# Graph attention stage of a four-layer GNN: the order of work inside a tick rewritten on TensorE, ScalarE and VectorE

## The chip, the cores and the metric

The kernel runs on one core of one Trainium2 chip. The metric is the device time of one launch in microseconds, as the median of several runs. Everything is in float32, with integer index tables; only flags are bf16.

## What is computed

`x` is a table of 50000 nodes by 96 features. There are 50000 edges, sorted by destination, each with a source, a destination, a weight and 96 attributes. Four graph layers follow one another, and each is added to its input and layer-normalised. The change is in the second one, attention over edges with 8 heads of 12 features:

```
x1 = layernorm(x + L0(x))
score = exp(clip(sum_head(K(x1)[src] * Q(x1)[dst] / sqrt(12) * E), -5, 5))
wV = segment_sum(V(x1)[src] * score, dst);  Z = segment_sum(score, dst)
x2 = layernorm(x1 + wV / (Z + 1e-6))
```

The bias is part of each product (a row of ones under the 96 feature rows). E was already made and stored by an earlier stage.

## The kernel before

The work is cut into 98 groups of 512 edges or nodes and goes through seven stages, A to G, one after the other. Each stage is a loop over ticks (`ticks`). In tick n every engine runs the steps of several groups: `at(k)` is the step for group n-k, so that `at(0)` belongs to the newest group and `at(6)` to the oldest. Within a tick an engine does the steps in the order in which `phase_d` of that engine writes them, in order and without overtaking, and engines meet only through semaphores. `.of(st)` waits for all parts of a signal of group `st`, `.of(st, 1)` for its first part, and `st.back(n)` is the group n ticks older, whose buffer is used again. Nothing else plans the order.

Stage D is the attention. With the names of its signals, a group passes through these steps. The line numbers are those of the kernel before.

- SyncE loads source indices, own rows, edge products (`e_c`) and flags; GpSimd gathers the source rows with 4 indirect DMAs (L722).
- TensorE at(0): `turn` of the own rows into bank 1 (`own_turned`) and of the source rows into bank 0 (`src_turned`), 4 transposes each (L332).
- ScalarE at(0): copy of bank 0 to `xs_c` (`src_cols`, L1237).
- VectorE at(1): backward scan over bank 1 into `xf_c` (`filled`, L1472, tile `deep_cols`): the own row of each destination is spread over its edges.
- TensorE at(1): K product into bank 2 (`k_done`) and Q product into bank 3 (`q_done`), both L350. Here the wait before K was for both parts of `score` of the group before.
- VectorE at(2): score 1 = bank 2 times E (L1632, first part of `score`), score 2 = that times bank 3 (L1647, second part).
- TensorE at(3): sum over heads (bank 5, `sum_done`) and V product (bank 4, `v_done`).
- ScalarE at(3): clip and exp (L1224, L1227, `exped`). VectorE at(3): message (L1655, `msg`) and its backward scan (L1472, tile `heads`, `scanned`).
- TensorE at(4): 4 transposes of the scanned sums (L1025, bank 6) and `turn_back` of `xf_c` (L337, bank 7), then `y_turned`. ScalarE at(4): copy of Z (L1244, `z_kept`).
- VectorE at(5): reciprocal (L1624), division (L1640) and addition of x1 (L1651), the three parts of `divided`; statistics (L358) and their aggregation (L370) for the layer norm.
- ScalarE at(5): `ln_root`, Ln and Exp of the variance (L377, L379). VectorE at(6): four Newton steps of `ln_newton` (L389, L392, L395, L401). ScalarE at(6): the norm is applied (L416), at(7): the store is issued (L1085).

TensorE's order in a tick was sum, V, K, Q, own turn, source turn, turning back. VectorE's was Newton 0, fill scan, Newton 1, reciprocal, Newton 2, score 1, Newton 3, division, score 2, addition, message, statistics, message scan, aggregation. The fill scan also waits for `y_turned` of the group whose slot of `xf_c` it overwrites, four groups older: in VectorE's tick n+1 that is what TensorE turned back at the end of its tick n.

Of the kernel before, what the change touches and what calls it, by code (L numbers as in the profile page):

```python
# [23 lines left out]
T = 4  # L24
# [9 lines left out]
DEPTH = 4  # L34
# [103 lines left out]
def gnn_kernel(nc, a, out):  # L138
# [48 lines left out]
    with ExitStack() as ctx:  # L187
# [160 lines left out]
        def times_cols(pe, bank, cols, weight):  # L348

            return pe.matmul(psum[bank][0:weight.shape[1], :], weight, cols, start=True, stop=True)  # L350
# [515 lines left out]
        def _(pe):  # L866
# [128 lines left out]
            def phase_d(at):  # L995
                if st := at(3):
                    pe.wait_ge(*sd["score"].of(st))
                    if old := st.back(1):
                        pe.wait_ge(*sd["exped"].of(old))
                    times_cols(pe, 5, sc_c[0:D, st.s2], head_sum[:, :]).then_inc(sd["sum_done"].sem, 1)  # L1000
                    if old := st.back(1):
                        pe.wait_ge(*sd["msg"].of(old))
                    times_cols(pe, 4, xs_c[:, st.s], w["L1_gnn_Wv"][:, :]).then_inc(sd["v_done"].sem, 1)
                if st := at(1):
                    pe.wait_ge(*sd["src_cols"].of(st))
                    if old := st.back(1):
                        pe.wait_ge(*sd["score"].of(old))
                    times_cols(pe, 2, xs_c[:, st.s], w["L1_gnn_Wk"][:, :]).then_inc(sd["k_done"].sem, 1)
                    pe.wait_ge(*sd["filled"].of(st))
                    times_cols(pe, 3, xf_c[:, st.s], w["L1_gnn_Wq"][:, :]).then_inc(sd["q_done"].sem, 1)  # L1010
                if st := at(0):
                    pe.wait_ge(*sd["x_in"].of(st))
                    if old := st.back(1):
                        pe.wait_ge(*sd["filled"].of(old))
                    turn(pe, 1, xo[:, st.s]).then_inc(sd["own_turned"].sem, 1)
                    pe.wait_ge(*sd["src_in"].of(st))
                    if old := st.back(1):
                        pe.wait_ge(*sd["src_cols"].of(old))
                    turn(pe, 0, xs[:, st.s]).then_inc(sd["src_turned"].sem, 1)
                if st := at(4):  # L1020
                    pe.wait_ge(*sd["scanned"].of(st))
                    if old := st.back(1):
                        pe.wait_ge(*sd["divided"].of(old))
                    for t in range(T):
                        pe.transpose(attn_rows(6)[:, t, :], lanes(wv_c[0:DZ, st.s2])[:, :, t], ident[0:DZ, 0:DZ])  # L1025
                    turn_back(pe, 7, xf_c[0:D, st.s]).then_inc(sd["y_turned"].sem, 1)

            ticks(pe, NG, 4, phase_d)

# [49 lines left out]
        def _(act):  # L1079
# [137 lines left out]
            def phase_d(at):  # L1217
                if st := at(7):
                    store(st, sd["x2_stored"], sd["ln1_act"], flat(x2[:, st.s2]), x2_t, NG - 1 - st.g)
                if st := at(3):  # L1220
                    act.wait_ge(*sd["sum_done"].of(st))
                    if old := st.back(2):
                        act.wait_ge(*sd["msg"].of(old))
                    act.activation(ex_c[0:DZ, st.s2], psum[5][0:DZ, :], ACT.Relu, bias=five[0:DZ, 0:1])\  # L1224
                        .then_inc(sd["exped"].sem, 1)
                    act.wait_ge(*sd["exped"].of(st, 1))
                    act.activation(ex_c[0:DZ, st.s2], ex_c[0:DZ, st.s2], ACT.Exp, bias=five[0:DZ, 1:2])\  # L1227
                        .then_inc(sd["exped"].sem, 1)
                if st := at(6):
                    if old := st.back(2):  # L1230
                        act.wait_ge(*sd["x2_stored"].of(old))
                    ln_apply_act(act, sd, 1, st, y_r[:, st.s2], x2[:, st.s2])
                if st := at(0):
                    act.wait_ge(*sd["src_turned"].of(st))
                    if old := st.back(DEPTH):
                        act.wait_ge(*sd["v_done"].of(old))
                    act.activation(xs_c[0:D, st.s], psum[0][0:D, :], ACT.Copy).then_inc(sd["src_cols"].sem, 1)  # L1237
                if st := at(5):
                    ln_root(act, sd, 1, st)
                if st := at(4):  # L1240
                    act.wait_ge(*sd["y_turned"].of(st))
                    if old := st.back(2):
                        act.wait_ge(*sd["divided"].of(old))
                    act.activation(z_r[:, st.s2, 0], attn_rows(6)[:, :, D:DZ], ACT.Copy, bias=1e-6)\  # L1244
                        .then_inc(sd["z_kept"].sem, 1)

            ticks(act, NG, 7, phase_d)


# [65 lines left out]
        def _(dve):  # L1315
# [291 lines left out]
            def phase_d(at):  # L1607
                norm, last, sums, score, fill = at(6), at(5), at(3), at(2), at(1)
                q = sd["divided"]
                if st := norm:  # L1610
                    ln_newton(dve, sd, 1, st, 0)
                if st := fill:

                    dve.wait_ge(*sd["meta_in"].of(st))
                    dve.wait_ge(*sd["own_turned"].of(st))
                    old = st.back(DEPTH)
                    if old:
                        dve.wait_ge(*sd["q_done"].of(old))
                    scan(sd, st, "filled", xf_c, lambda q: q.s, psum[1][0:D, :], True, old and sd["y_turned"].of(old))
                if st := norm:  # L1620
                    ln_newton(dve, sd, 1, st, 1)
                if st := last:
                    dve.wait_ge(*sd["z_kept"].of(st))
                    dve.reciprocal(z_r[:, st.s2, 1], z_r[:, st.s2, 0]).then_inc(q.sem, 1)  # L1624
                if st := norm:
                    ln_newton(dve, sd, 1, st, 2)
                if st := score:
                    dve.wait_ge(*sd["edge_in"].of(st))
                    dve.wait_ge(*sd["k_done"].of(st))
                    if old := st.back(2):  # L1630
                        dve.wait_ge(*sd["scanned"].of(old))
                    dve.tensor_tensor(sc_c[0:D, st.s2], psum[2][0:D, :], e_c[0:D, st.s], ALU.mult)\  # L1632
                        .then_inc(sd["score"].sem, 1)
                if st := norm:
                    ln_newton(dve, sd, 1, st, 3)
                if st := last:
                    dve.wait_ge(*q.of(st, 1))
                    if old := st.back(2):
                        dve.wait_ge(*sd["ln1_act"].of(old))
                    dve.tensor_tensor(y_r[:, st.s2].rearrange("p t (h c) -> p t h c", c=HD),  # L1640
                                      attn_rows(6)[:, :, 0:D].rearrange("p t (h c) -> p t h c", c=HD),
                                      z_r[:, st.s2, 1].unsqueeze(3).to_broadcast([P, T, HEADS, HD]), ALU.mult)\
                        .then_inc(q.sem, 1)
                if st := score:
                    dve.wait_ge(*sd["score"].of(st, 1))
                    dve.wait_ge(*sd["q_done"].of(st))
                    dve.tensor_tensor(sc_c[0:D, st.s2], sc_c[0:D, st.s2], psum[3][0:D, :], ALU.mult)\  # L1647
                        .then_inc(sd["score"].sem, 1)
                if st := last:
                    dve.wait_ge(*q.of(st, 2))  # L1650
                    dve.tensor_tensor(y_r[:, st.s2], y_r[:, st.s2], rows_of(7), ALU.add).then_inc(q.sem, 1)  # L1651
                if st := sums:
                    dve.wait_ge(*sd["exped"].of(st))
                    dve.wait_ge(*sd["v_done"].of(st))
                    dve.scalar_tensor_tensor(sc_c[0:DZ, st.s2], ex_c[0:DZ, st.s2], math.exp(5.0), psum[4][0:DZ, :],  # L1655
                                             ALU.min, ALU.mult).then_inc(sd["msg"].sem, 1)
                if st := last:
                    dve.wait_ge(*q.of(st))
                    ln_stats(dve, sd, 1, st, y_r[:, st.s2])
                if st := sums:  # L1660
                    dve.wait_ge(*sd["msg"].of(st))
                    old = st.back(2)
                    scan(sd, st, "scanned", wv_c, s2, sc_c[0:DZ, st.s2], True, old and sd["y_turned"].of(old), DZ)
                if st := last:
                    ln_aggr(dve, sd, 1, st)
# [121 lines left out]
```

## Time and profile before

| | before |
|---|---|
| median of 3 runs | 5260.32 us |
| lowest and highest | 5243.93 and 5261.24 us |
| the profiled execution | 5253.58 us |
| its span in the profile | 5252.0 us |
| stage D in that span, from its first to its last score 2 | 2304.8 to 3123.4 us |
| VectorE busy over the span | 3088.7 us, 59% |
| TensorE busy over the span | 3013.8 us, 57% |
| GpSimd busy over the span | 3653.8 us, 70% |
| mean granted clock of TensorE | 0.663 of full |

The shares are means over seven stages that different engines bound, so that stage D must be read by itself. In the profile a group of instructions is named by line, engine and the tiles that it writes and reads. A matmul of float32 appears as two records of 256 columns where the output has 512. Records of the same engine overlap a little: the start of the next one tells how long a step holds the engine, the record's own length includes its tail.

### The profile page before, as it was taken

The numbers are of one execution on the slowest core, as the hardware profiler recorded it, in microseconds if no ns is written. First come the engines' busy times: TensorE is split into PE (matmuls) and PEld (weight loads), VectorE is DVE, ScalarE is ACT, GpSimd is POOL, SyncE is SP. The second block draws the span as 40 slices with busy tenths as digits, with TensorE's granted clock in tenths as the row PEclk, the third lists the DMA queues.
The fourth block names the chain that finished last, engine by engine and source line by source line (L and its number), as shares of the span: only waits on it lengthen the run. The fifth ranks groups of instructions, "written<-read, shape, count | busy, mean of one in ns | idle before, by whom it ended". The sixth has DMA issues, their size and how long they took to land.

```text
span 5252.0 us, 93071 instructions
## 1 busy us (share of the span) xinstructions
PE 3013.8 (57%) x13532; PEld 2231.1 (42%) x13532; DVE 3088.7 (59%) x12803; ACT 2333.9 (44%) x6469; POOL 3653.8 (70%) x3549
## 2 busy tenths in 40 slices
PE   0787677888788677767777767777333311111111
PEld 0776656666666455533434435554222211111111
DVE  2566545555555688868787776777555534444444
ACT  0555445555556466644444444445455512121211
POOL 0777777777776777765555527776777777777777
PEclk9768656555666777778888887777555555555555
DMA  9777766666666888854443425554666633333332
GB/s 40 186 193 198 184 161 182 184 179 184 179 184 166 210 231 231 235 138 110 106 108 104 106 82 124 133 133 126 160 174 176 171 87 81 84 79 81 76 77 54
DMA packets 1041662, 748.29 MB, mean 142 GB/s; under 512 B 607016, under 2 KB 976282, under 8 KB 1041454
## 3 DMA queue, kind: packets, MB, share of 16 engines
q1 hardware_dynamic: 880078, 523.05, 39.6%
q0 software_dynamic: 119168, 166.62, 15.9%
q10 hardware_dynamic: 42336, 57.82, 3.0%
q14 instruction: 62, 0.51, 0.0%
q8 instruction: 18, 0.29, 0.0%
HBM read 442.39 MB, written 313.23 MB: 144 GB/s over the span
## 4 chain that ended last, share of the span: by engine, by line
issue 31%; POOL 30%; PE 16%; DMA 8%; DVE 7%; ACT 3%; SPq 3%; POOLq 2%; DVEq 1%; ACTq 0%
POOL deep_rows L722 9%; POOL src_rows L722 7%; PE bank L350 7%; POOL wide_rows L722 7%; PE bank L332 5%; POOL out_dram L728 5%; PE bank L344 3%; DMA deep_rows<-x_t,srcs 3%; POOL node_t L728 2%; DVE cols L1472 2%; SPq L468 1%; DMA srcs<-source 1%; DMA node_t<-meta 1%; DVE heads L1647 1%; ACT rows L416 1%
## 5 line engine op out<-in xcount | busy, mean ns | idle before, releaser
L722 POOL DMA_INDIRECT deep_rows<-x_t,srcs x1176 | 1241.1, 1055 | 686.7 <-DMA srcs<-source 359.0
L332 PE MATMUL bank<-ident,deep_rows 128*96 128x128 f32 x3136 | 681.4, 370 | 1314.3 <-DMA deep_rows<-mean_t,srcs 859.2
L416 ACT ACTIVATE rows<-rows,ln_s 128x96 f32<-128x96 f32 x1960 | 753.4, 455 | 933.6 <-DVE ln_s L401 922.0
L332 PEld LDWEIGHTS bank<-ident,deep_rows 128*96 128x96 f32 x3136 | 502.2, 174 | 1479.4 <-DMA deep_rows<-mean_t,srcs 670.9
L1472 DVE TENSOR_TENSOR_SCAN cols<-flag,cols,bank 96x512 f32<-96x512 bf16 x485 | 616.1, 1270 | 733.8 <-PE bank L332 683.6
L344 PE MATMUL bank<-L_gnn_W,cols 96*128 96x96 f32 (+1 forms) x3136 | 613.1, 368 | 207.9 <-DVE cols L1472 132.3
L344 PEld LDWEIGHTS bank<-L_gnn_W,cols 96*128 96x128 f32 (+1 forms) x3136 | 563.7, 274 | 355.8 <-ACT cols L1268 145.3
L728 POOL DMA_INDIRECT node_t<-meta x392 | 388.6, 991 | 236.9 <-DMA meta<-meta_t 123.3
L722 POOL DMA_INDIRECT deep_rows<-h_t,srcs x392 | 427.3, 1090 | 155.0 <-issue 111.9
L722 POOL DMA_INDIRECT deep_rows<-mean_t,srcs x392 | 400.5, 1022 | 135.7 <-issue 118.5
L332 PE MATMUL bank<-ident,rows 128*96 128x128 f32 x1568 | 365.1, 378 | 219.5 <-ACT rows L1161 119.7
L722 POOL DMA_INDIRECT src_rows<-node_t,meta x392 | 393.5, 1004 | 130.2 <-issue 119.1
L722 POOL DMA_INDIRECT wide_rows<-node_t,meta x392 | 399.1, 1018 | 119.5 <-issue 119.5
L728 POOL DMA_INDIRECT out_dram<-rows,meta x392 | 390.8, 997 | 125.2 <-issue 118.8
L332 PEld LDWEIGHTS bank<-ident,rows 128*96 128x96 f32 x1568 | 251.6, 177 | 473.0 <-DVE rows L1460 201.9
L344 PE MATMUL bank<-L_gnn_W_loop,cols 97*128 97x96 f32 x2352 | 439.5, 351 | 2.9 <-ACT cols L1122 2.0
L344 PEld LDWEIGHTS bank<-L_gnn_W_loop,cols 97*128 97x128 f32 x2352 | 430.3, 273 | 5.7 <-ACT cols L1122 2.5
L358 DVE BATCH_NORM_STATS2 ln_st<-rows 128x6 f32<-128x96 f32 x2352 | 428.5, 244 | 7.0
L1460 DVE TENSOR_TENSOR rows<-src_rows,meta 128x384 f32<-128x384 f32 x98 | 55.1, 562 | 509.3 <-issue 286.7
L416 ACT ACTIVATE deep_rows<-deep_rows,ln_s 128x96 f32<-128x96 f32 x392 | 151.1, 456 | 439.3 <-DVE ln_s L401 434.4
L370 DVE BATCH_NORM_AGGREGATE ln_mv<-ln_st 128x2 f32<-128x6 f32 x3136 | 291.6, 154 | 77.9 <-DVE ln_st L358 72.5
L377 ACT ACTIVATE ln_s<-ln_mv,eps_col 128x4 f32<-128x4 f32 x784 | 226.2, 288 | 231.2 <-DVE ln_mv L370 223.2
(158 smaller groups left out, 5227.5 us busy)
## 6 DMA issues: line engine op xcount, KB each, us to landing
deep_rows<-x_t SPq DMA_DIRECT2D x490, 192.0 KB
x_t<-rows SPq DMA_DIRECT2D x294, 192.0 KB
node_t<-wide_rows SPq DMA_DIRECT2D x98, 388.0 KB
h_t<-rows SPq DMA_DIRECT2D x196, 192.0 KB, 2.7
x_t<-rows ACTq DMA_DIRECT2D x196, 192.0 KB, 3.3
flag<-flags_b SPq DMA_DIRECT2D x294, 96.0 KB
flag<-flags_f SPq DMA_DIRECT2D x196, 96.0 KB
x_own<-wide_rows SPq DMA_DIRECT2D x98, 192.0 KB
```

Source lines behind the costliest of these rows:

```text
L332: last = pe.transpose(order(psum[bank][0:D, :])[:, :, t], rows[:, t, :], ident[:, :])
L344: last = pe.matmul(rows_of(bank)[:, t, :], lanes(cols)[:, :, t], weight, start=(i == 0), stop=(i == len(products) - 1))
L350: return pe.matmul(psum[bank][0:weight.shape[1], :], weight, cols, start=True, stop=True)
L358: last = dve.bn_stats(ln_tiles[n - 1][0][:, st.s2, t, :], y[:, t, :])
L370: last = dve.bn_aggr(mv[:, st.s2, t, :], stats[:, st.s2, t, :])
L377: act.activation(sc[:, st.s2, 1, :], mv[:, st.s2, :, 1], ACT.Ln, bias=eps_col[:, 0:1]).then_inc(ac.sem, 1)
L416: last = act.activation(result[:, t, :], y[:, t, :], ACT.Identity, bias=sc[:, st.s2, 6, t:t + 1], scale=sc[:, st.s2, 5, t:t + 1])
L468: sp.dma_start(tile[0:D, 0:D], a[n]).then_inc(s_weights, 16)
L722: pool.indirect_dma_start(out=tile, out_offset=None, in_=table, in_offset=bass.IndirectOffsetOnAxis(ap=index, axis=0), bounds_check=table. ...
L728: pool.indirect_dma_start(out=table, out_offset=bass.IndirectOffsetOnAxis(ap=index, axis=0), in_=tile, in_offset=None, bounds_check=scale ...
L1460: dve.tensor_tensor(result[:, st.s2], rows, weight, ALU.mult).then_inc(s["weighted"].sem, 1)
L1472: dve.tensor_tensor_scan(order(result[0:rows, slot(st), :]), order(flag[0:rows, st.s, :]), order(data), initial=initial, op0=ALU.mult, op1 ...
```

## The change

TensorE: K waits only for score 1 of the group before, and the wait for score 2 stands ahead of Q. The at(4) block moves from the end of the tick to between Q and the own turn, and within it the filled tile is turned back first, the scanned sums after it. ScalarE: the root of the norm is taken one tick later (at(6) in place of at(5)) and ahead of the clip; the copy of Z stands between the norm's application and the copy of the source columns. VectorE: the Newton steps stand after score 1, after the division, after score 2 and after the addition. No instruction is added or taken away, apart from one more wait; no tile, bank or DMA is changed.

```diff
 (TensorE, phase_d, at(1))
-                        pe.wait_ge(*sd["score"].of(old))
+                        pe.wait_ge(*sd["score"].of(old, 1))
                     times_cols(pe, 2, xs_c[:, st.s], w["L1_gnn_Wk"][:, :]).then_inc(sd["k_done"].sem, 1)
                     pe.wait_ge(*sd["filled"].of(st))
+                    if old := st.back(1):
+                        pe.wait_ge(*sd["score"].of(old))
                     times_cols(pe, 3, xf_c[:, st.s], w["L1_gnn_Wq"][:, :]).then_inc(sd["q_done"].sem, 1)
+                if st := at(4):
+                    pe.wait_ge(*sd["scanned"].of(st))
+                    if old := st.back(1):
+                        pe.wait_ge(*sd["divided"].of(old))
+                    turn_back(pe, 7, xf_c[0:D, st.s])
+                    for t in range(T):
+                        last = pe.transpose(attn_rows(6)[:, t, :], lanes(wv_c[0:DZ, st.s2])[:, :, t],
+                                            ident[0:DZ, 0:DZ])
+                    last.then_inc(sd["y_turned"].sem, 1)
                 if st := at(0):
...
-                if st := at(4):
-                    pe.wait_ge(*sd["scanned"].of(st))
-                    if old := st.back(1):
-                        pe.wait_ge(*sd["divided"].of(old))
-                    for t in range(T):
-                        pe.transpose(attn_rows(6)[:, t, :], lanes(wv_c[0:DZ, st.s2])[:, :, t], ident[0:DZ, 0:DZ])
-                    turn_back(pe, 7, xf_c[0:D, st.s]).then_inc(sd["y_turned"].sem, 1)
 (ScalarE, phase_d)
                     store(st, sd["x2_stored"], sd["ln1_act"], flat(x2[:, st.s2]), x2_t, NG - 1 - st.g)
+                if st := at(6):
+                    ln_root(act, sd, 1, st)
                 if st := at(3):
...
                     ln_apply_act(act, sd, 1, st, y_r[:, st.s2], x2[:, st.s2])
+                if st := at(4):
+                    act.wait_ge(*sd["y_turned"].of(st))
...
                 if st := at(0):
...
-                if st := at(5):
-                    ln_root(act, sd, 1, st)
-                if st := at(4):
...
 (VectorE, phase_d: the calls of ln_newton, in the new order of the large operations)
-                    ln_newton(dve, sd, 1, st, 0)        before the fill scan
-                    ln_newton(dve, sd, 1, st, 1)        before the reciprocal
-                    ln_newton(dve, sd, 1, st, 2)        before score 1
-                    ln_newton(dve, sd, 1, st, 3)        before the division
+                    ln_newton(dve, sd, 1, st, 0)        before the division
+                    ln_newton(dve, sd, 1, st, 1)        before score 2
+                    ln_newton(dve, sd, 1, st, 2)        before the addition
+                    ln_newton(dve, sd, 1, st, 3)        before the message
```

## Rows read from the trace of the kernel before

**Rows 1.** Tile heads: score 2, with count, durations min/median/max, first and last start.

```profile
L1647 DVE TENSOR_TENSOR heads<-heads,bank x98: 668/672/684, 2304.8 to 3123.4; 96x512 f32<-96x512 f32 x98
```

**Rows 2.** Windows: stage D, a full-clock tick, a slower tick; busy us, clock, DMA share, GB/s.

```profile
core 0: us, PE busy (x) PEld busy (x) DVE busy (x) ACT busy (x) POOL busy (x), PEclk, DMA share, GB/s
...
2304.80:3123.40 818.60, 603.50 (x2303) 333.14 (x2304) 642.66 (x1895) 384.65 (x944) 441.70 (x380) 0.88 0.40 105
...
2349.61:2357.13 7.52, 5.25 (x24) 2.79 (x24) 6.71 (x21) 4.01 (x11) 6.00 (x6) 1.00 0.41 103
3014.00:3024.30 10.30, 8.59 (x25) 4.78 (x25) 6.67 (x21) 4.13 (x11) 4.85 (x6) 0.67 0.34 91
```

**Rows 3.** Waits, 2340 to 3120 us: total us, times, longest.

```profile
POOL deep_rows L722 <- DMA srcs<-source: 248.8, 84, 6.2
PE bank L350 <- DVE heads L1647: 209.4, 92, 2.7
DVE ln_s L389 <- ACT ln_s L379: 142.8, 90, 3.4
```

**Rows 4.** Timeline, TensorE over a tick at full clock: start, us, [idle before].

```profile
2349.61 1.10 PE L350 MATMUL bank<-deep_cols,L_gnn_Wk 97*96 97x512 f32 x2 [2.26 <-DVE heads L1647]
...
2350.55 1.02 PE L350 MATMUL bank<-deep_cols,L_gnn_Wq 97*96 97x512 f32 x2
...
2351.41 1.04 PE L332 MATMUL bank<-ident,deep_rows 128*96 128x128 f32 x8
...
2352.28 0.52 PE L1025 MATMUL bank<-ident,heads 104*128 104x104 f32 x4
...
2352.64 0.50 PE L337 MATMUL bank<-ident,deep_cols 96*128 96x96 f32 x4
...
2352.97 1.03 PE L350 MATMUL bank<-heads,head_sum 96*104 96x512 f32 x2
...
2353.84 1.02 PE L350 MATMUL bank<-deep_cols,L_gnn_Wv 97*104 97x512 f32 x2
...
2357.13 1.10 PE L350 MATMUL bank<-deep_cols,L_gnn_Wk 97*96 97x512 f32 x2 [2.27 <-DVE heads L1647]
```

**Rows 5.** The same timeline, ScalarE's root and VectorE's tick behind it.

```profile
2352.37 0.35 DVE L370 BATCH_NORM_AGGREGATE ln_mv<-ln_st 128x2 f32<-128x6 f32 x4
...
2352.98 0.28 ACT L377 ACTIVATE ln_s<-ln_mv,eps_col 128x4 f32<-128x4 f32 x1
2353.29 0.20 ACT L379 ACTIVATE ln_s<-ln_s 128x4 f32<-128x4 f32 x1
...
2353.53 0.24 DVE L389 SCALAR_TENSOR_TENSOR ln_s<-ln_mv,ln_s 128x4 f32<-128x4 f32 x1 [0.81 <-ACT ln_s L379]
...
2353.74 1.27 DVE L1472 TENSOR_TENSOR_SCAN deep_cols<-flag,deep_cols,bank 96x512 f32<-96x512 bf16 x1
...
2355.00 0.34 DVE L1624 RECIPROCAL z_rows<-z_rows 128x32 f32<-128x32 f32 x1
...
2355.28 0.67 DVE L1632 TENSOR_TENSOR heads<-bank,deep_cols 96x512 f32<-96x512 f32 x1
...
2355.94 0.54 DVE L1640 TENSOR_TENSOR rows<-bank,z_rows 128x384 f32<-128x384 f32 x1
...
2356.41 0.67 DVE L1647 TENSOR_TENSOR heads<-heads,bank 96x512 f32<-96x512 f32 x1
2357.00 0.54 DVE L1651 TENSOR_TENSOR rows<-rows,bank 128x384 f32<-128x384 f32 x1
```

**Rows 6.** Timeline, TensorE in a tick that begins at the half clock.

```profile
3013.69 2.02 PE L350 MATMUL bank<-deep_cols,L_gnn_Wk 97*96 97x512 f32 x2 [1.72 <-DVE heads L1647]
3015.50 1.92 PE L350 MATMUL bank<-deep_cols,L_gnn_Wq 97*96 97x512 f32 x2
```

**Rows 7.** Timeline, a gather of GpSimd and the scan that runs beside it.

```profile
2351.19 1.26 DVE L1472 TENSOR_TENSOR_SCAN heads<-flag,heads 104x512 f32<-104x512 bf16 x1
2351.23 2.04 POOL L722 DMA_INDIRECT deep_rows<-x_t,srcs  x1 [0.30 <-issue]
```

**Rows 8.** Tile srcs: GpSimd's gathers, 2340 to 3090 us, ns min/median/max.

```profile
L722 POOL DMA_INDIRECT deep_rows<-x_t,srcs x355: 998/1004/2412, 2339.7 to 3087.7; - x178
```

More of the change, by code:

```diff
@@ L1232, in phase_d @@
                     ln_apply_act(act, sd, 1, st, y_r[:, st.s2], x2[:, st.s2])
[L1233 to L1237, printed above, removed]
-                if st := at(5):
-                    ln_root(act, sd, 1, st)
                 if st := at(4):
@@ L1245, in phase_d @@
                         .then_inc(sd["z_kept"].sem, 1)
+                if st := at(0):
+                    act.wait_ge(*sd["src_turned"].of(st))
+                    if old := st.back(DEPTH):
+                        act.wait_ge(*sd["v_done"].of(old))
+                    act.activation(xs_c[0:D, st.s], psum[0][0:D, :], ACT.Copy).then_inc(sd["src_cols"].sem, 1)
             ticks(act, NG, 7, phase_d)
@@ L1609, in phase_d @@
                 q = sd["divided"]
-                if st := norm:
-                    ln_newton(dve, sd, 1, st, 0)
                 if st := fill:
@@ L1619, in phase_d @@
                     scan(sd, st, "filled", xf_c, lambda q: q.s, psum[1][0:D, :], True, old and sd["y_turned"].of(old))
-                if st := norm:
-                    ln_newton(dve, sd, 1, st, 1)
                 if st := last:
@@ L1624, in phase_d @@
                     dve.reciprocal(z_r[:, st.s2, 1], z_r[:, st.s2, 0]).then_inc(q.sem, 1)
-                if st := norm:
-                    ln_newton(dve, sd, 1, st, 2)
                 if st := score:
@@ L1634, in phase_d @@
                 if st := norm:
-                    ln_newton(dve, sd, 1, st, 3)
+                    ln_newton(dve, sd, 1, st, 0)
                 if st := last:
@@ L1643, in phase_d @@
                         .then_inc(q.sem, 1)
+                if st := norm:
+                    ln_newton(dve, sd, 1, st, 1)
                 if st := score:
@@ L1648, in phase_d @@
                         .then_inc(sd["score"].sem, 1)
+                if st := norm:
+                    ln_newton(dve, sd, 1, st, 2)
                 if st := last:
@@ L1651, in phase_d @@
                     dve.tensor_tensor(y_r[:, st.s2], y_r[:, st.s2], rows_of(7), ALU.add).then_inc(q.sem, 1)
+                if st := norm:
+                    ln_newton(dve, sd, 1, st, 3)
                 if st := sums:
```

## The prediction

> **What bounds the kernel now.** I first looked up the tiles that only stage D uses, to find its place in the span. Score 2 runs 98 times, first at 2304.8 and last at 3123.4 us, so 97 ticks take 818.6 us, 8.44 us each [rows 1]. All other stages keep their instructions and order and take what they took; the change can move only these 819 us (and some us of ramp at either end).
>
> The windows show that no engine is full there: in 818.6 us VectorE is busy 642.7, TensorE 603.5, ScalarE 384.7, GpSimd 441.7, and the DMA engines 0.40 [rows 2]. A stage with nobody full is bound by a loop of waits, so the list of waits comes next. Two waits return once in every tick: K of TensorE for score 2 of VectorE, 209.4 us over 92 times, and Newton 0 of VectorE for the root of ScalarE, 142.8 us over 90 times [rows 3]. GpSimd waits longer in total, 248.8 us, but for its next indices, which SyncE loads only when buffers come free: it is ahead of the others and paced by them.
>
> The timeline of one tick gives the loop. Score 2 starts at 2356.41 and K at 2357.13, 0.72 later [rows 4, 5]. TensorE then runs without a gap K (0.94 from start to start), Q (0.86), the two turns (0.87), the transposes of the sums (0.36) and the turning back (0.33) [rows 4], and only then may the fill scan begin, as it waits for `y_turned`. From the fill scan to score 2 are 2.67 us (2353.74 to 2356.41) [rows 5]. At full clock this loop is 0.72 + 0.94 + 0.86 + 0.87 + 0.36 + 0.33 + 2.67 = 6.75, and yet the tick took 7.52 [rows 2]. The rest is the second loop: aggregation ends at 2352.72, the root runs from 2352.98 to 2353.49, Newton 0 starts at 2353.53, after 0.81 us of idle VectorE, and the fill scan stands behind it [rows 5]. So at full clock VectorE is the bound: 6.71 us of work [rows 2] and 0.81 of waiting for the root.
>
> Not every tick is at full clock (2.4 GHz). The mean of the stage is 0.88 [rows 2], which is 24% of the time at the half level (1.2 GHz). K takes 1.81 us from start to start there (3013.69 to 3015.50) against 0.94 [rows 4, 6], and such a tick took 10.30 us with VectorE busy for only 6.67 [rows 2]. In those ticks TensorE's part of the loop is the bound. What TensorE did before the clock fell: it sat idle 2.26 us of each 7.52 in one piece, ahead of K [rows 4].
>
> **The change, part by part.** No operation is added, so that each part moves a wait.
>
> 1. Root in the next tick, Newton 0 behind score 1. The 0.81 us of idle VectorE go: the root (0.51 us) now runs while VectorE does the fill scan, reciprocal and score 1, and Newton 0 asks for it 2.1 us after the fill scan's start (score 1 starts at 1.54 and holds the engine about 0.6) [rows 5]. The root is ahead of the clip on ScalarE now, and clip, exp and then the message wait behind it for the aggregation; the message comes more than 3.8 us after the fill scan begins (the addition starts at 3.26) [rows 5], and ScalarE works only 4.01 us in a tick [rows 2]. I cost it at nothing; with that cover gone it would cost the root's 0.51.
> 2. Newton steps moved. Each holds VectorE as long as before; one fewer stands between fill scan and score 2, which shortens that piece by under 0.1, in the total nothing. Newton 3 comes after the addition, so that the norm's application starts about 1.2 us later, and behind it on ScalarE stand the copies of Z and of the source columns. Z is wanted 1.26 us into the next tick (reciprocal) and K wants the columns still later; ScalarE has 2.7 us to spare in a tick of 6.71. Nothing.
> 3. K ahead of score 2, Q behind it. K's 0.94 us leave the loop: it needs only score 1, which starts 1.13 us before score 2 [rows 5]. Of the 2.26 us of idle TensorE one piece of some 1.3 stays ahead of K and a small one ahead of Q.
> 4. The at(4) block between Q and the own turn. The fill scan of the next tick then waits for the own turn, the later of the two; the source turn, half of 0.87, leaves the loop. The wait for `divided` now stands ahead of both turns. The addition ends 1.13 us after score 2 started (2357.54), plus a Newton step of 0.1; Q starts at 0.72 and holds the engine until 1.58. So Q covers it by 0.35. Uncovered it would cost at most the addition's 0.54.
>
> Together TensorE's loop at full clock is 0.72 + Q 0.86 + turning back 0.33 + transposes 0.36 + own turn 0.43 + 0.2 for the end of its record + 2.67 = 5.6 us, below VectorE's 6.71. TensorE's own work is 5.25 [rows 2]. At half clock the four TensorE terms double to 3.96, and the loop is 7.55.
>
> So a tick costs 6.71 where the clock is full. That is also the floor, since VectorE's work is the same. If 24% of the ticks still ran at the half level throughout, the mean would be 6.71 + 0.24 x 0.84 = 6.91. TensorE's idle time falls from 30% (2.27 of 7.52) to 22% (1.46 of 6.71) and is in two pieces, which should hold the clock at least as well as now. I take the middle of 6.71 and 6.91 and a little for uneven ticks: 6.85. The stage is then 97 x 6.85 = 664 us, 154 less than 818.6. The profiled execution of 5253.58 would become 5099; the median of the runs is 6.7 above it, so I predict 5105 us.
>
> **A rule against the change.** The gathers of GpSimd last 1.00 us in the median, but up to 2.41 [rows 8]; the one shown took 2.04 with the message scan beside it, and the scan took its usual 1.26 [rows 7]. The Trainium skill (SBUF — State Buffer, Who interferes with whom) says that a VectorE instruction with two SBUF inputs contends with a GpSimd instruction that reads SBUF, and that the one that comes second is blocked. By that rule, the trace agrees as far as the gather goes, but no row here shows VectorE as the one that is blocked.
>
> **The rivals.**
>
> GpSimd becomes the bound. A tick has four gathers of 1.00 + 0.30 us, 5.2, and one is stretched by up to 1.41 by the scan [rows 7, 8]: 6.6, under 6.71 by a hair. With VectorE never idle the four small Newton steps could each add 0.1: 7.0 to 7.1 a tick, 97 x 7.1 = 689, which gives 5131. For it speaks that the stretching is real; against it that GpSimd waits 248.8 us in the stage, 2.7 a tick [rows 3]. A clock that falls more often than I assume gives about the same time.
>
> Another wait takes the root's place: the tick stays near the 7.52 of the best ticks now. It could be the message for the clip behind the root, or the fill scan for an own turn that stands behind `divided`; the price is 0.8 a tick. 97 x 7.52 = 729, so 5171. The covers of parts 1 and 4 speak against it, the thin 0.35 in part 4 for it.
>
> It does nothing: if the ticks slowed by the clock stay as they are and set the pace of those after them, the mean stays near 8.4, so about 5260. Against it: at half clock too the loop loses K and the source turn, 2.7 us of about 10.3.
>
> Slower: TensorE's clock stays at half for the whole stage, because its work is now spread over two shorter idle pieces and has no long run without one. Its work would be about 10.3 us a tick (0.94, 0.86, 0.87, 0.36, 0.33 and 0.87 from start to start at full clock, and some 0.9 for V [rows 4]: 5.13, doubled), and TensorE the bound: 97 x 10.3 = 999, so 5441. It decides from the point where more than about half of the time is at the low level (TensorE's work is then 5.1 / 0.6 = 8.5 a tick). The whole tick of 7.52 had clock 1.00 with 2.3 us of idle in it [rows 2], so shorter idle pieces should not lower it. The Trainium skill (TensorE: Matmul & The Clock Gate, Part 4: PE-mode transpose) says that transposes do not count as busy work for the clock. They are 1.56 of the 5.13 us and stand together before and after the change; the full-clock tick with all of them in it does not bear the rule out.
>
> **How the numbers follow.** VectorE bound at 6.7 to 7.0 a tick: 0.62, 5105 us, by itself 5085 to 5125. GpSimd or clock at about 7.1: 0.13. Near 7.52: 0.14. Nothing: 0.07. Slower: 0.04. A measurement of this kernel tells about 0.5%, 26 us, from no change. Faster by more than that: 0.62 + 0.13 + 0.14 = 0.89; within it 0.07; slower 0.04. The low end of the range is the floor, 97 x 6.71 = 651, 168 less, from the lowest run of before (5243.9): 5076. The high end is the rival at 7.52: 5171. What is left out is the last two cases and a little at either end.
>
> **What would show it.** In the profile after, Newton 0's wait for the root should be gone from the waits of the stage and VectorE busy at 95% or more there, against 79% now. K should wait for score 1 (L1632's successor) for about 1.3 us and no longer for score 2; Q should wait some 0.3. The distance of the first to the last score 2 should be 650 to 680 us, the stage's clock 0.9 or more. I am wrong if VectorE still has an idle piece in each tick (then its releaser names the rival), if gathers follow each other at 0.30 us without a break (GpSimd), or if the clock in the stage is below 0.8.

## The result and the profile after

The changed kernel takes 5054.0 us (median of 4 runs, 5047.5 to 5058.1), the kernel before 5252.1 (5238.2 to 5261.2): ratio 0.9623, interval 0.9607 to 0.9640, 198 us less. That is below the low end of the range, 5076. The profiled execution took 5047.52 us, its span is 5045.9.

I read the same views in the same order. Score 2 of the changed kernel:

```profile
L1647 DVE TENSOR_TENSOR heads<-heads,bank x98: 673/694/765, 2296.8 to 2918.1; 96x512 f32<-96x512 f32 x98
```

Its 97 ticks take 621.3 us, 6.41 each, against 818.6 and 8.44 [rows 1]: 197.3 us of the 206 us between the two profiled spans. Nearly all the rest, 8.0 us, lies ahead of the first score 2 (2304.8 against 2296.8), in stages whose code is the same, and is scatter of single executions. The windows, for the stage and for one tick:

```profile
2296.80:2918.10 621.30, 528.88 (x2304) 260.34 (x2304) 618.30 (x1892) 383.97 (x945) 443.06 (x380) 1.00 0.53 138
2503.15:2509.61 6.46, 5.48 (x25) 2.71 (x24) 6.46 (x22) 4.06 (x11) 4.81 (x5) 1.00 0.53 141
```

VectorE is now busy 618.3 of 621.3 us, and TensorE's granted clock is 1.00 over the whole stage, against 0.88 [rows 2]. From one score 2 to the next it is 6.4 to 6.6 us in 91 of the 97 ticks. Before, 46 ticks took 7.5 to 8.0 us, all at clock 1.00 and 7.73 in the mean; 37 took 8.6 to 9.4, at a mean clock of 0.80 to 0.82; and 10 took 10.3 to 10.5, at 0.67 or 0.68. So the tick of 7.52 that the prediction reads [rows 4] is one of the shortest at full clock, and the 47 slower ticks together cost 75 us more than as many of 7.73. The waits from 2340 to 2920 us (total us, times, longest):

```profile
ACT rows L416 <- DVE ln_s L401: 145.2, 90, 2.0
...
PE bank L350 <- DVE heads L1630: 77.3, 88, 1.0
...
POOL deep_rows L722 <- DMA srcs<-source: 33.9, 28, 2.3
```

Newton 0's wait of 142.8 us [rows 3] is gone, K waits for score 1 (L1630) 0.88 us a time where it waited 2.28 for score 2, and GpSimd's wait for its indices has fallen from 248.8 to 33.9. VectorE's tick in the timeline (start, us):

```profile
2502.88 0.36 DVE L370 BATCH_NORM_AGGREGATE ln_mv<-ln_st 128x2 f32<-128x6 f32 x4
...
2503.15 1.25 DVE L1476 TENSOR_TENSOR_SCAN deep_cols<-flag,deep_cols,bank 96x512 f32<-96x512 bf16 x1
...
2504.31 0.33 DVE L1624 RECIPROCAL z_rows<-z_rows 128x32 f32<-128x32 f32 x1
2504.55 0.63 DVE L1630 TENSOR_TENSOR heads<-bank,deep_cols 96x512 f32<-96x512 f32 x1
...
2505.10 0.15 DVE L389 SCALAR_TENSOR_TENSOR ln_s<-ln_mv,ln_s 128x4 f32<-128x4 f32 x1
2505.17 0.56 DVE L1638 TENSOR_TENSOR rows<-bank,z_rows 128x384 f32<-128x384 f32 x1
2505.24 0.24 PEld L350 LDWEIGHTS bank<-deep_cols,L_gnn_Wk 97*96 97x96 f32 x2 [1.73 <-DVE heads L1630]
2505.24 1.10 PE L350 MATMUL bank<-deep_cols,L_gnn_Wk 97*96 97x512 f32 x2 [0.88 <-DVE heads L1630]
...
2505.63 0.16 DVE L392 SCALAR_TENSOR_TENSOR ln_s<-ln_s 128x4 f32<-128x4 f32 x1
2505.70 0.69 DVE L1647 TENSOR_TENSOR heads<-heads,bank 96x512 f32<-96x512 f32 x1
2506.30 0.16 DVE L395 SCALAR_TENSOR_TENSOR ln_s<-ln_s 128x4 f32<-128x4 f32 x1
2506.37 0.55 DVE L1653 TENSOR_TENSOR rows<-rows,bank 128x384 f32<-128x384 f32 x1
2506.44 0.24 PEld L350 LDWEIGHTS bank<-deep_cols,L_gnn_Wq 97*96 97x96 f32 x2 [0.96 <-DVE heads L1647]
...
2506.84 0.16 DVE L401 SCALAR_TENSOR_TENSOR ln_s<-ln_mv,ln_s 128x4 f32<-128x4 f32 x1
2506.91 0.69 DVE L1659 SCALAR_TENSOR_TENSOR heads<-heads,bank 104x512 f32<-104x512 f32 x1
...
2507.51 0.74 DVE L358 BATCH_NORM_STATS2 ln_st<-rows 128x6 f32<-128x96 f32 x4
...
2508.16 1.27 DVE L1476 TENSOR_TENSOR_SCAN heads<-flag,heads 104x512 f32<-104x512 bf16 x1
...
2509.34 0.36 DVE L370 BATCH_NORM_AGGREGATE ln_mv<-ln_st 128x2 f32<-128x6 f32 x4
...
2509.61 1.25 DVE L1476 TENSOR_TENSOR_SCAN deep_cols<-flag,deep_cols,bank 96x512 f32<-96x512 bf16 x1
```

Here is what the prediction's floor missed. Each record starts before the one ahead of it has ended: the division starts at 2505.17 under Newton 0 (2505.10 to 2505.25), the next fill scan at 2509.61 under an aggregation that ends at 2509.70. A small operation holds the engine for 0.07 us, though its record is 0.15 long. From fill scan to fill scan the starts are 6.46 apart. The 6.71 of before was the union of the records of one tick. It held the aggregation with its tail, 0.35, as an idle piece came behind it, and Newton 0 standing alone with 0.21 from its start to the fill scan's (2353.53 to 2353.74) [rows 5]. In the changed kernel the aggregation holds the engine for 0.27 (2509.34 to 2509.61) and Newton 0 for 0.07: together 0.22 of the 0.25 us between 6.71 and 6.46. Where the engine has no idle piece, these tails lie under other work.

### The profile page after: what moved, and what is told of

It is laid out like the page before. It is cut to its first block, busy times and chain, and to the rows that moved or that the text cites. A ratio compares the mean times of both kernels' runs of the same rounds, so it can differ in the third digit from the quotient of the medians.

```text
span 5045.9 us, 93168 instructions
## 1 busy us (share of the span) xinstructions
PE 2944.5 (58%) x13532; PEld 2169.4 (43%) x13532; DVE 3064.4 (61%) x12803; ACT 2334.1 (46%) x6469; POOL 3648.8 (72%) x3549
## 4 chain that ended last, share of the span: by engine, by line
POOL 34%; issue 34%; DVE 9%; DMA 8%; PE 7%; SPq 2%; ACT 2%; POOLq 2%; DVEq 1%; ACTq 0%
POOL deep_rows L722 11%; POOL src_rows L722 8%; POOL wide_rows L722 7%; POOL out_dram L728 5%; POOL node_t L728 3%; DMA deep_rows<-x_t,srcs 3%; PE bank L344 2%; PE bank L332 2%; PE bank L350 2%; DVE ln_st L358 2%; SPq L468 1%; DMA srcs<-source 1%; DVE deep_cols L1476 1%; DMA node_t<-meta 1%; DVE cols L1476 1%
## 5 line engine op out<-in xcount | busy, mean ns | idle before, releaser
L332 PE MATMUL bank<-ident,deep_rows 128*96 128x128 f32 x3136 | 643.7, 354 | 1314.1 <-DMA deep_rows<-mean_t,srcs 858.3
L332 PEld LDWEIGHTS bank<-ident,deep_rows 128*96 128x96 f32 x3136 | 469.7, 166 | 1400.8 <-DMA deep_rows<-mean_t,srcs 673.6
```

The source lines that it names most:

```text
L332: last = pe.transpose(order(psum[bank][0:D, :])[:, :, t], rows[:, t, :], ident[:, :])
```

## The experiments

Theory A: the tick is the longest of three loops, each to be reckoned alone: VectorE's own steps from start to start, the root's loop, and TensorE's loop at the clock that it has. Theory B: only one part paid and the other was slack. Later runs added C, that TensorE's clock falls because its idle piece ahead of K is long and that the fallen clock makes the long ticks, and D, that the clock does not matter. The kernel before ran beside the experiments, at medians of 5239.1 us beside the first four, 5235.1 beside the next four and 5235.5 beside the last.

| run | median us | ratio to before, interval | K's mean wait, us | clock | ticks, us |
|---|---|---|---|---|---|
| before | 5252.1 | 1 | 2.28 | 0.88 | 7.5 to 10.5 |
| changed | 5054.0 | 0.9623 (0.9607 to 0.9640) | 0.88 | 1.00 | 6.46 |
| e1_tensor_part | 5258.2 | 1.0037 (1.0014 to 1.0060) | 2.05 | 0.86 | 7.5, 9.1, 10.5 |
| e2_root_part | 5206.7 | 0.9935 (0.9914 to 0.9955) | 1.72 | 0.78 | 6.98, 8.6, 10.2 |
| e3_k_waits | 5080.6 | 0.9699 (0.9678 to 0.9720) | 1.32 | 0.95 | 6.46, 6.85, 8.1 |
| e4_block_last | 5041.7 | 0.9622 (0.9602 to 0.9642) | 0.88 | 1.00 | 6.46 |
| e5_v_twice | 5205.9 | 0.9951 (0.9938 to 0.9965) | 1.47 | 0.91 | 7.5 to 9.4 |
| e9_root_v_twice | 5092.0 | 0.9732 (0.9705 to 0.9759) | 0.90 | 1.00 | 6.98 |
| e6_recip_twice | 5054.8 | 0.9658 (0.9630 to 0.9686) | 1.09 | 1.00 | 6.67 |
| e10_root_first | 5147.0 | 0.9832 (0.9802 to 0.9861) | 1.57 | 0.87 | 7.3 to 8.0, few 8.6 |
| e11_v_thrice | 5162.0 | 0.9861 (0.9845 to 0.9878) | 0.78 | 1.00 | 7.67, 7.94 |
| e7_no_newton | 5017.2 | 0.9583 (0.9567 to 0.9599) | 0.71 | 1.00 | 6.24 |
| e8_recip_on_scalar | 5016.8 | 0.9588 (0.9569 to 0.9608) | 0.66 | 1.00 | 6.26 |
| e12_both_left_out | 5001.7 | 0.9554 (0.9536 to 0.9572) | 0.51 | 1.00 | 6.04 |

K's wait is the total over the times of the row in which K waits for VectorE, from 2340 to 2850, 2900, 2920 or 3120 us; the clock is that of the same part of the stage in a window. The ticks are the distances between starts of score 2. Wait, clock and ticks are those of the profiled execution, which for e2_root_part was the slowest of its five (5270.7 us).

### e1_tensor_part: TensorE's part alone

The edit is TensorE's hunks of the diff; ScalarE and VectorE as before.

> TensorE's part of the change alone; ScalarE and VectorE as before. Theory A (each loop counts by itself: the tick is the longest of VectorE's own steps from start to start, of the root's loop and of TensorE's loop, with the clock): the root's loop stays, aggregation, root, Newton 0, fill scan, so the tick is 7.45 to 7.55 us, also where the clock is at half, because TensorE's loop is 5.6 at full and 7.55 at half. The kernel then takes 5054 + 94 x 1.05 = about 5153 us. Theory B (the order on TensorE is what paid; VectorE's idle 0.81 ahead of Newton 0 was only slack): the tick falls below 6.9 and the kernel is within 40 us of the changed one.

Both theories missed: 19 us more than before in place of 86 less. Of 97 ticks 44 took the expected 7.2 to 8.0, but 35 took 8.4 to 9.7 and 13 more than 10. A tick in which the clock fell, from the timeline:

```profile
2411.35 1.60 PE L332 MATMUL bank<-ident,deep_rows 128*96 128x128 f32 x8
2411.38 0.35 DVE L370 BATCH_NORM_AGGREGATE ln_mv<-ln_st 128x2 f32<-128x6 f32 x4
...
2412.99 0.59 ACT L1241 ACTIVATE deep_cols<-bank 96x512 f32<-96x512 f32 x1 [3.91 <-PE bank L332]
2413.48 0.28 ACT L377 ACTIVATE ln_s<-ln_mv,eps_col 128x4 f32<-128x4 f32 x1
...
2414.03 0.16 DVE L389 SCALAR_TENSOR_TENSOR ln_s<-ln_mv,ln_s 128x4 f32<-128x4 f32 x1 [2.30 <-ACT ln_s L379]
2414.39 1.28 DVE L1476 TENSOR_TENSOR_SCAN deep_cols<-flag,deep_cols,bank 96x512 f32<-96x512 bf16 x1 [0.19 <-issue]
```

The aggregation is done at 2411.73, but the root starts 1.75 us later, behind the copy of the source columns, and the copy waits for the source turn, which now is TensorE's last step ahead of the sum. So the root's loop holds TensorE too: at half clock it grows with Q, the at(4) block and both turns. The loops are not to be reckoned alone. (e10 below takes the root out from behind that copy.)

### e2_root_part: ScalarE's and VectorE's part alone

> ScalarE's and VectorE's part alone; TensorE as before. Theory A: VectorE no longer waits for the root, TensorE's loop remains: 0.72 + K 0.94 + Q 0.86 + turns 0.87 + transposes 0.36 + turning back 0.33 + 2.6 = 6.7 at full clock, about 10.2 in ticks that run at half. TensorE's idle piece ahead of K is some 1.6 us in place of 2.27. If the clock still falls for a fifth of the time: mean tick 7.2 to 7.6, kernel 5125 to 5160 us; if it stays full: 6.7, kernel 5077 us. Theory B: the root was slack, so the tick stays at 8.2 to 8.5 and the kernel at 5215 to 5250 us.

At full clock it does what A said, 6.98 (33 ticks of the profiled execution), and the root's wait is gone. But the clock fell more than I allowed: 0.78, with 47 ticks near 10.2, many of which follow one another, as TensorE's timeline shows:

```profile
2506.89 2.02 PE L350 MATMUL bank<-deep_cols,L_gnn_Wk 97*96 97x512 f32 x2 [1.73 <-DVE heads L1643]
...
2517.11 2.02 PE L350 MATMUL bank<-deep_cols,L_gnn_Wk 97*96 97x512 f32 x2 [1.67 <-DVE heads L1643]
...
2527.33 2.02 PE L350 MATMUL bank<-deep_cols,L_gnn_Wk 97*96 97x512 f32 x2 [1.66 <-DVE heads L1643]
```

K runs at half in each of them (2.02 against 1.10 [rows 4]). The median, 32 us less than before, is 47 above the 5160 at the top of A's estimate. The profiled execution took 5270.7 and the four others 5194 to 5207, with mean granted clocks over the whole kernel of 0.644 against 0.651 to 0.657: how often the clock falls differs between executions.

The two parts alone give +19 and -32 us, together -13; the whole change gives -198. Some 185 us belong to neither part by itself.

### e3_k_waits and e4_block_last: one edit undone on TensorE

```diff
 e3:                     if old := st.back(1):
-                        pe.wait_ge(*sd["score"].of(old, 1))
+                        pe.wait_ge(*sd["score"].of(old))
 e4: the lines of `if st := at(4):` stand behind those of `if st := at(0):`, not ahead of them
```

> The changed kernel, but K waits for both scores again (part 3 undone). Theory A: TensorE's loop takes K back in, 0.72 + 0.94 + 0.86 + 0.69 + 0.43 + 0.2 + 2.6 = 6.44, level with VectorE's 6.46, and the idle time is in one piece of 1.3 us: 6.5 to 6.6 a tick, 5055 to 5070 us, clock 1.00. Theory B: an early K is much of the gain: above 6.9 a tick, 5095 us or more.

> The changed kernel, but the at(4) block stands at the end of TensorE's tick again (part 4 undone, the order within the block kept). The fill scan then waits for the end of the block, with both turns ahead of it: 0.72 + 0.86 + 0.87 + 0.69 + 0.2 + 2.6 = 5.94, still under VectorE's 6.46. Theory A: 6.46 a tick, no difference to the changed kernel, within 10 us of 5054. Theory B: the position of the block is what paid: 0.4 a tick or more, 5090 us or more.

e4 is as A says: same ratio, same tick. Where the block stands is worth nothing once K is early. e3 costs 0.0076, 40 us, more than A's upper 16, and again by the clock: 59 ticks took the 6.4 to 6.6 of VectorE's bound, 21 took 6.85 or so and 13 took 8.1. With K waiting for both scores the idle time is one piece, of 1.22 us where the tick is 6.47 and of 1.61 behind a tick of 6.85. TensorE's timeline, up to a fall:

```profile
2393.47 1.10 PE L350 MATMUL bank<-deep_cols,L_gnn_Wk 97*96 97x512 f32 x2 [1.22 <-DVE heads L1645]
...
2400.33 1.23 PE L350 MATMUL bank<-deep_cols,L_gnn_Wk 97*96 97x512 f32 x2 [1.61 <-DVE heads L1645]
2401.35 1.91 PE L350 MATMUL bank<-deep_cols,L_gnn_Wq 97*96 97x512 f32 x2
```

After the first ticks the clock falls 14 times in e3, each time behind a piece of 1.6 us, of which there are 21; it never falls behind the 71 shorter ones. Why some ticks take 6.85 at full clock is not shown. e2 differs from e3 only in where the block stands and in the order within it, and that is worth 0.0236, 124 us: its ticks of 6.98 at full clock, against 6.46, let the idle piece grow to 1.73.

### e5_v_twice, e9_root_v_twice, e11_v_thrice: more work for TensorE

```diff
                     if old := st.back(1):
                         pe.wait_ge(*sd["msg"].of(old))
+                    times_cols(pe, 4, xs_c[:, st.s], w["L1_gnn_Wv"][:, :])
                     times_cols(pe, 4, xs_c[:, st.s], w["L1_gnn_Wv"][:, :]).then_inc(sd["v_done"].sem, 1)
```

The line is added once to the kernel before (e5) and to e2_root_part (e9), and twice to the kernel before (e11).

> The kernel before with the V product computed twice in each tick (same operands, same bank, same result): 0.9 us more work for TensorE, put into the idle piece of 2.26 us ahead of K. Theory C (the clock falls because that piece is so long; it is what makes half of the ticks of before 9 to 10.5 us): the clock stays at full and every tick is the root's loop of 7.5 us: 97 x 7.52 = 730 in place of 818.6, so 85 to 90 us less than the kernel before, in spite of the added work. Theory D (the clock has nothing to do with it, or TensorE's own loop sets the pace): no gain, or a loss of up to 0.9 x 97 = 87 us.

> ScalarE's and VectorE's part alone (as in the run e2_root_part, where ticks were 6.98 us at full clock and 10.2 where it fell) with the V product computed twice. Theory C: the idle piece of 1.8 us shrinks to 0.9, the clock stays at full, every tick takes 6.98: 97 x 7.0 = 679, 140 us less than the kernel before, against 33 less without the second V. Theory D: no better than e2_root_part, a loss of up to 87 us against it.

> The kernel before with the V product computed three times in each tick: 1.75 us more work for TensorE, which leaves some 0.6 us of idle time ahead of K (2.27 - 1.7). With two V products 1.57 was left, the clock was still at half for part of the time (0.91) and the gain only 30 us. Theory C: with 0.6 the clock stays at 1.00, and every tick is the root's loop of 7.52: 85 to 90 us less than the kernel before. Theory D: the third V adds work and saves nothing: the same as with two, or up to 87 us more.

e9 decides: 87 us more TensorE work in the stage (0.9 x 97) made the kernel 115 us faster than e2_root_part (5206.7 to 5092.0; 106 us by the two ratios, each to the kernel before beside it). The idle piece went from 1.72 to 0.90, the clock from 0.78 to 1.00, and 94 of 97 ticks take 6.9 to 7.1. In TensorE's timeline a full-clock K stands behind a short piece of idle time:

```profile
2501.89 1.88 PE L350 MATMUL bank<-deep_cols,L_gnn_Wv 97*104 97x512 f32 x4
2504.64 1.10 PE L350 MATMUL bank<-deep_cols,L_gnn_Wk 97*96 97x512 f32 x2 [0.87 <-DVE heads L1644]
```

In e5 the piece is still 1.47 and the clock 0.91: a third of the gain that I expected (29 of 88). In e11 it is 0.78, the clock 1.00 and the gain 73 us. Its ticks, 7.7 in the mean, are those that the kernel before has at full clock (7.73 in the mean); the 7.52 that I reckoned with was the shortest kind. So C holds as to the clock and D falls, and two readings agree on what the fallen clock cost the kernel before: 73 us by e11, 75 by its own slow ticks. That leaves some 123 us for the shorter tick, 97 x (7.73 - 6.46).

The length of the piece does not decide by itself. In the kernel before, of 38 pieces of 2.3 to 2.5 us that began at full clock, 23 had a fall behind them and 15 had none. And a second V makes the piece shorter and TensorE's share of work larger at once, so that these runs do not tell the two apart.

### e10_root_first: what held e1 back

```diff
+                if st := at(5):
+                    ln_root(act, sd, 1, st)
                 if st := at(0):
                     act.wait_ge(*sd["src_turned"].of(st))
...
-                if st := at(5):
-                    ln_root(act, sd, 1, st)
```

> TensorE's part of the change alone (as e1_tensor_part), but on ScalarE the root at(5) stands ahead of the copy of the source columns. In e1_tensor_part the root stood behind that copy, and so behind all of TensorE's tick, which is twice as long at the half clock: ticks of 7.5, 9.1 and 10.4. Theory A with this loop added: the root is free of TensorE, a tick is 7.5 us at full clock and hardly more at half (7.55), the clock stays near 0.87: 97 x 7.55 = 732, 80 to 90 us less than the kernel before. Rival: the half clock itself stretches the ticks by another path, then 0 to 30 us less.

88 us less than before, as expected, though the clock is 0.87, as low as in e1. Two blocks of lines swapped on ScalarE are worth 111 us (5258.2 to 5147.0; 107 by the ratios). So a half clock costs little as long as no loop becomes longer by it than the others; it cost much in e1 because the root stood behind TensorE. It is not free: in the 14 ticks of e10 with a mean clock of 0.57 to 0.64 TensorE is busy almost without a break, and they take 8.0 to 8.6 us.

### e6, e7, e8, e12: what bounds the changed kernel

```diff
 e6 (VectorE, one reciprocal more, to a tile that is not read)
                     dve.reciprocal(z_r[:, st.s2, 1], z_r[:, st.s2, 0]).then_inc(q.sem, 1)
+                    dve.reciprocal(rank_row[:, 0:T * HEADS].rearrange("p (t h) -> p t h", t=T), z_r[:, st.s2, 0])
 e7 (root: Exp writes field 5 of ln_s, the one that is applied; Newton 0 to 2 left out)
-                    ln_newton(dve, sd, 1, st, 0)
...
+                    dve.scalar_tensor_tensor(sc[:, st.s2, 6, :], mv[:, st.s2, :, 0], -1.0, sc[:, st.s2, 5, :],
+                                             ALU.mult, ALU.mult).then_inc(sd["ln1_dve"].sem, 1)
...
 e8 (ScalarE)
-                    act.activation(z_r[:, st.s2, 0], attn_rows(6)[:, :, D:DZ], ACT.Copy, bias=1e-6)\
+                    act.activation(z_r[:, st.s2, 0], attn_rows(6)[:, :, D:DZ], ACT.Ln, bias=tiny_col[:, 0:1])\
+                        .then_inc(sd["z_kept"].sem, 1)
+                    act.wait_ge(*sd["z_kept"].of(st, 1))
+                    act.activation(z_r[:, st.s2, 1], z_r[:, st.s2, 0], ACT.Exp, scale=-1.0)\
                         .then_inc(sd["z_kept"].sem, 1)
 e8 (VectorE)
-                    dve.reciprocal(z_r[:, st.s2, 1], z_r[:, st.s2, 0]).then_inc(q.sem, 1)
```

> The changed kernel with one more reciprocal of the same size in VectorE's tick, written to a tile that is not read. If VectorE's steps from start to start are the bound of the changed kernel, the tick grows by that step, 0.24 us, to 6.70: 23 us more than the changed kernel. If another loop were the bound or close to it, less than 10 us.

> The changed kernel without the refinement of the root in the attention stage: ScalarE's Exp writes the factor that is used, and of the four small VectorE operations only the last is left (three left out, output a little less exact). If VectorE's steps from start to start are the bound, each small operation costs its step of 0.07 and not its record of 0.15: tick 6.46 - 3 x 0.07 = 6.25, 20 us less than the changed kernel. If the records counted: 6.01, 43 us less. If another loop is close behind: no difference.

> The changed kernel with the reciprocal of Z computed on ScalarE as exp(-ln(Z + 1e-6)), two small activations in place of the copy, and none on VectorE. VectorE loses a step of 0.24 us: tick 6.22, 23 us less than the changed kernel (ratio to the kernel before about 0.958). If ScalarE's order makes a new loop (Z is now wanted 0.2 us later on ScalarE and 1.4 us into VectorE's next tick), less or nothing.

> Both of the last two together: reciprocal of Z on ScalarE and no refinement of the root (output a little less exact). VectorE's steps sum to 6.46 - 0.24 - 0.21 = 6.01. If VectorE is still the bound: 6.01, 43 us less than the changed kernel. If GpSimd comes first (4 gathers of 1.30, one or more stretched by a scan, about 6.0 to 6.1) or TensorE with a gap (5.6 to 5.9): the gathers then follow each other at 0.30 us without waits, at 6.05 or so a tick, 38 us less.

The tick comes within 0.04 us of what VectorE's starts gave: 6.67 for 6.70 (e6), 6.24 for 6.25 (e7), 6.26 for 6.22 (e8), 6.04 for 6.01 (e12). In time, by the ratios against the changed kernel's 0.9623, e6 costs 18 us where 23 were expected (the two intervals overlap), e7 gives 21 (20 expected), e8 18 (23) and e12 36 (43 or 38). The added reciprocal in e6 holds the engine 0.21 us for a record of 0.28:

```profile
2501.24 0.32 DVE L1624 RECIPROCAL z_rows<-z_rows 128x32 f32<-128x32 f32 x1
2501.48 0.28 DVE L1625 RECIPROCAL rank_row<-z_rows 128x32 f32<-128x32 f32 x1
2501.69 0.62 DVE L1631 TENSOR_TENSOR heads<-bank,deep_cols 96x512 f32<-96x512 f32 x1
```

Three small operations fewer give 0.22, by their starts and not by their records of 0.15. e8 beats both kernels and computes all that they compute. In e12 GpSimd has no room left, as its timeline shows:

```profile
2599.40 1.00 POOL L723 DMA_INDIRECT deep_rows<-x_t,srcs  x1 [0.30 <-issue]
2600.70 1.00 POOL L723 DMA_INDIRECT deep_rows<-x_t,srcs  x1 [0.30 <-issue]
2602.01 1.00 POOL L723 DMA_INDIRECT deep_rows<-x_t,srcs  x1 [0.30 <-issue]
2603.32 1.82 POOL L723 DMA_INDIRECT deep_rows<-x_t,srcs  x1 [0.30 <-issue]
2605.44 1.00 POOL L723 DMA_INDIRECT deep_rows<-x_t,srcs  x1 [0.30 <-issue]
```

Four gathers from 2599.40 to 2605.44 are 6.04, a tick, and one of them is stretched by 0.82 beside the message scan. VectorE is as full: its own steps from one fill scan to the next are 6.04 too (2598.47 to 2604.51), without idle time. Which of the two holds the tick there is not shown; above 6.04 us a tick it is not GpSimd. The Trainium skill's rule on two SBUF inputs against a GpSimd that reads SBUF (SBUF — State Buffer, Who interferes with whom) agrees with that one gather, which began 0.26 us behind the scan. That the second is the blocked one is not borne out by the starts in the profile: in the kernel before, 83 gathers were stretched beside the message scan, 28 of them had begun up to 0.35 us ahead of it, and the scan took 1.23 to 1.29 us all the same.

## Why the prediction was wrong

The direction, the stage and the new bound (VectorE without idle time) were right. The size was not: I gave 154 us for the stage, and it gave 197. Of the 51 us between 5105 and 5054, 43 are in the stage and 8 are the scatter ahead of it.

- "That is also the floor, since VectorE's work is the same" is the step that failed. The 6.71 us were busy time and not the distance between starts. The floor is 6.46, 0.25 a tick, 24 us in 97 ticks. It also set the low end of the range: 97 x 6.46 = 627, 192 less than 818.6, from 5243.9 gives 5052, and the range would have held 5054, by 2 us.
- "The middle of 6.71 and 6.91": the clock was taken to stay at half for part of the time. It is 1.00; 0.14 a tick, 14 us. The prediction named the two shorter idle pieces as a reason for that and did not draw the conclusion. The remaining 5 us are the first three ticks, which the sum counted like the others: they took 4.47, 4.55 and 5.71 us.
- Part 1, the root: 0.81 of idle VectorE gone, right. That it could be priced alone was wrong. By itself (e2) it lengthens the time at half clock, since the shorter tick is bound by TensorE's loop and 1.72 us of idle time stay in one piece.
- Part 3, K early: I counted its 0.94 us out of the loop. Undone (e3) it costs 40 us, of which 6.46 against 6.44 explains nothing; what it does is to cut the idle piece ahead of K to 0.88. Some 1.3 and 0.3 us were forecast for the two pieces. From start to start Q begins 0.26 later than its place right behind K (1.20 for 0.94), so that the second was right and the first too long, as was the tick.
- Part 4, the block: no cost, right. No gain either once K is early (e4), which the sum did not say; its thin cover held, but by less than 0.35: Q holds TensorE for 0.94 (2506.44 to 2507.38) in place of 0.86, and the weight load behind it waits for the addition in 86 ticks, up to 0.3 us.
- The loop at half clock, 7.55, cannot stand for a tick that is at half throughout: TensorE's own work would then be 10.3 us, as the prediction itself says under "Slower". In e10, where this loop can be seen, ticks at a mean clock of 0.77 took 7.3 to 7.9, but those at 0.57 to 0.64 took 8.0 to 8.6. With the clock at 1.00 the changed kernel did not put it to the test. The root's loop was only reckoned at full clock; at half it holds TensorE as well (e1). The sum "5.1 / 0.6 = 8.5" does not belong to half of the time at the low level either: that is a mean clock of 0.75, and 6.8 us.
- The rivals: GpSimd fills its time only at 6.04. No other wait took the root's place. "Slower" had the sign of the clock wrong: with two shorter pieces it stays up. The rule on transposes that the prediction cites there finds no support: in the kernel before, TensorE was at work without a break in eight stretches at half clock of which transposes made up five sixths (the first begins at 2375.4 us), and the clock rose at the end of each.

The runs do not say how the 185 us of interaction divide exactly between the clock and the longer root loop: e10 (111 us from the order on ScalarE) and e9 (115 us from the clock) overlap. Nor do they say what else the full-clock tick of 7.73 has over 7.52.

## What to carry to other kernels

Where an engine will be full, its floor is the sum of the distances between starts, not the busy time of a tick with holes in it: the tails of records lie under the next ones. Two loops that meet on an engine cannot be priced one by one; ask for each what it takes at TensorE's half clock, and whether a wait behind another engine's copy pulls TensorE into it. If TensorE idles in one piece per tick, look at the clock too: shortening that piece can be worth more than the loop that it belongs to, as in e9. And before reckoning with one tick, see how many ticks are like it.

## What was unexpected

More work for TensorE made the kernel faster: 0.9 us more a tick, 115 us less in all (e9). Among the fourteen kernels the clock was 1.00 where K's mean wait was 0.51 to 1.09 us, and 0.78 to 0.95 where it was 1.32 to 2.28, each with one such piece a tick of 6 to 10 us. And a low clock does not tell the time by itself: e1 and e10 ran at 0.86 and 0.87, with ratios of 1.0037 and 0.9832.
